# Scores of the first three steps placed among the value projections of an attention and FFN block

### What does this kernel compute?

```python
h = concat([patches @ W.T + b + pos, txt], axis=1)          # 8 x 164 x 256
n = layernorm(h)
q, k, v = n @ w_q, n @ w_k, n @ w_v                          # per head, 64 wide
a = softmax(where(causal, q @ k.T / 8, -inf))
h = h + concat_heads(a @ v) @ w_o
n = layernorm(h)
# every linear of the FFN quantizes its activations per row (8 bit) and its weights to -1, 0, 1
out = h + bitlinear(square(relu(bitlinear(n, w_gate))) * bitlinear(n, w_up), w_down)
```

### Which lines change?

Scores of steps 0, 1 and 2 move from after gaps 12, 14 and the first turn to gaps 11, 12 and 13, each with its row maximum, exponential and row inverse. The value projections of tile 2 write to the two `pt_ps` banks instead of `bank_ad`. The image sum moves on VectorE from gap 10 to behind the first row maximum, at gap 11. The FFN transpose group of tile 2 moves from gap 10 to gap 11. The image transposes now also wait for the ScalarE copy of the last value projection.

```diff
@@ FFN_PLAN
-    10: [("turn", 2, 0)],
+    11: [("turn", 2, 0)],
@@
+        v2_banks = [pt_ps[:, 0, :], pt_ps[:, 1, :]]
@@ ScalarE, between(n)
+                        elif n == GAPS - 3:
+                            exps(0)
                         elif n == GAPS - 2:
-                            exps(0)
+                            exps(1)
+                        elif n == GAPS - 1:
+                            exps(2)
                         elif n == GAPS:
                             img_copies()
-                            exps(1)
@@ ScalarE, turn(i)
                         if 0 < i < TURNS:
-                            exps(2 * i)
+                            if i > 1:
+                                exps(2 * i)
                             exps(2 * i + 1)
@@ ScalarE, copies of the values
-  nc.scalar.activation(v_txt[:, t - 1, cols], v_banks[half], ACT.Copy).then_inc(a_free, 1)
+  nc.scalar.activation(v_txt[:, t - 1, cols], (v_banks, v2_banks)[t - 1][half], ACT.Copy).then_inc(a_free, 1)
@@ TensorE, between(n)
                         if n == IMG_GAP:
                             image_scores()
+                        elif n == GAPS - 2:
+                            scores(1)
                         ...
-                        if n == GAPS - 2:
+                        if n == GAPS - 3:
                             scores(0)
                         elif n == GAPS - 1:
+                            scores(2)
                             image_transposes()
-                        elif n == GAPS:
-                            scores(1)
@@ TensorE, image_transposes()
                         pe.wait_ge(img_ready, unit.after(1, 1))
+                        taken("a", ("v", 2, 1))
@@ TensorE, scores(j)
                         if j == 1:
-                            taken("a", A_ORDER[-1])
+                            taken("a", ("v", 1, 1))
@@ TensorE, turn(i)
                         if i < TURNS:
-                            scores(2 * i)
+                            if i > 1:
+                                scores(2 * i)
                             scores(2 * i + 1)
@@ TensorE, value projections
-                            if n > 0:
-                                taken("a", ("v", V_ORDER[n - 1], half))
+                            if t == 1:
+                                taken("a", ("v", 0, half))
+                            elif t == 2:
+                                taken("d", ("img", 0))
                             else:
                                 taken(*(("a", ("k", PAIRS - 2)), ("d", ("q", PAIRS - 2)))[half])
-                            products(v_banks[half][0:ROWS[t], :], ...
+                            products((v2_banks if t == 2 else v_banks)[half][0:ROWS[t], :], ...
@@ VectorE, between(n)
+                        elif n == GAPS - 2:
+                            row_inverse(0)
+                            row_max(1)
+                        elif n == GAPS:
+                            image_copies()
+                            row_inverse(2)
                         ...
-                        if n == IMG_GAP + 2:
+                        if n == GAPS - 3:
+                            row_max(0)
                             image_sum()
-                        elif n == GAPS - 2:
-                            row_max(0)
                         elif n == GAPS - 1:
-                            row_inverse(0)
-                        elif n == GAPS:
-                            row_max(1)
-                            image_copies()
                             row_inverse(1)
+                            row_max(2)
@@ VectorE, turn(i)
                         if i < TURNS:
-                            row_max(2 * i)
+                            if i > 1:
+                                row_max(2 * i)
                             row_max(2 * i + 1)
...
-                            if k < STEPS:
+                            if 2 < k < STEPS:
                                 row_inverse(k)
```

More of the change, by code:

```diff
@@ L1166, in one_pass @@
                         for half in range(2):
-                            if n > 0:
-                                taken("a", ("v", V_ORDER[n - 1], half))
+                            if t == 1:
+                                taken("a", ("v", 0, half))
+                            elif t == 2:
+                                taken("d", ("img", 0))
                             else:
                                 taken(*(("a", ("k", PAIRS - 2)), ("d", ("q", PAIRS - 2)))[half])
-                            products(v_banks[half][0:ROWS[t], :], lambda h, c: x_halves[h][:, c, TILE_COLS[t]],
+                            products((v2_banks if t == 2 else v_banks)[half][0:ROWS[t], :], lambda h, c: x_halves[h][:, c, TILE_COLS[t]],
                                      lambda h, c: v_halves[h][:, c, half * BANK:(half + 1) * BANK]).then_inc(a_full, 1)
```

### What did one profiled run look like?

The page is one execution under the profiler, slowest core; times in us unless marked ns, Lnnn a source line. Parts: engine busy times, 40 slices in busy tenths (PEclk is TensorE's granted clock), DMA queues, the critical chain, the costliest instruction groups (busy, mean ns, idle before and its releaser), DMA issues.

```text
span 355.0 us, 7734 instructions
## 1 busy us (share of the span) xinstructions
PE 308.8 (87%) x2823; PEld 250.6 (71%) x2830; DVE 242.3 (68%) x721; ACT 174.3 (49%) x476; POOL 97.3 (27%) x189
## 2 busy tenths in 40 slices
PE   0891896889999998899999989899999998999475
PEld 0881895667799876677898757678998576789133
DVE  1578277448858869378588784786788746866993
ACT  1552646576621565467314655664146655641461
POOL 3035050035511012355210113453100144440121
PEclk9996598999999999999999999999999999999785
DMA  8978100010000001100000001000000020000001
GB/s 226 339 240 297 50 2 0 7 29 2 3 3 0 2 1 33 40 3 2 2 2 1 1 17 51 10 1 4 2 0 2 2 63 10 3 3 0 0 3 38
DMA packets 14550, 13.23 MB, mean 37 GB/s; under 512 B 5232, under 2 KB 13856, under 8 KB 14512
## 3 DMA queue, kind: packets, MB, share of 16 engines
q1 hardware_dynamic: 13016, 10.75, 9.7%
q10 hardware_dynamic: 1496, 1.98, 1.9%
HBM read 10.21 MB, written 1.34 MB: 33 GB/s over the span
## 4 chain that ended last, share of the span: by engine, by line
PE 54%; issue 14%; DVE 10%; POOL 9%; ACT 3%; POOLq 0%; DVEq 0%
PE bank_ad L894 8%; PE pt_ps L894 7%; PE y_ps L1141 6%; PE pt_ps L913 5%; PE pt_ps L1119 5%; PE s_ps L946 4%; PE y_ps L1144 4%; PE s_ps L913 4%; PE s_ps L1099 3%; POOL p_txt_n L745 3%; DVE amax L1272 2%; PE bank_ad L1099 2%; PE pt_ps L1120 2%; POOL wo_lo L728 2%; DVE late L1276 1%
## 5 line engine op out<-in xcount | busy, mean ns | idle before, releaser
L745 POOL TENSOR_TENSOR p_txt_n<-late,row_inv 128x256 f32<-128x256 f32 x64 | 39.2, 613 | 58.3 <-DVE row_inv L1390 58.3
L836 ACT ACTIVATE late<-s_ps,neg_max 128x164 f32<-128x164 f32 x64 | 24.9, 393 | 23.1 <-DVE neg_max L1384 23.1
L1400 DVE COPY late<-pt_ps 128x256 f32<-128x256 f32 x64 | 26.3, 411 | 7.5 <-PE pt_ps L1120 6.7
L1141 PE MATMUL y_ps<-pt_img,v_bd 72*64 72x164 f32 x256 | 30.3, 315 | 0.0
L845 ACT ACTIVATE y_hi<-y_ps 128x328 fp32r<-128x328 f32 x32 | 14.2, 445 | 31.1 <-PE y_ps L1144 31.1
L836 ACT ACTIVATE late<-bank_ad,neg_max 128x164 f32<-128x164 f32 x64 | 24.8, 398 | 6.0 <-DVE neg_max L1384 6.0
L1119 PE MATMUL pt_ps<-ident,p_txt_n 128*128 128x128 f32 x128 | 26.0, 291 | 1.6 <-POOL p_img_n L745 1.2
L717 POOL TENSOR_TENSOR amax<-amax,w_coef 128x1 f32<-128x1 f32 (+1 forms) x12 | 2.3, 189 | 89.6 <-DVE late L1276 89.6
L1384 DVE TENSOR_REDUCE neg_max<-s_ps 128x2 f32<-128x328 f32 x32 | 15.8, 494 | 14.2 <-PE s_ps L1104 14.0
L1144 PE MATMUL y_ps<-late,v_txt 128*64 128x128 f32 x256 | 24.9, 272 | 0.0
L1411 DVE TENSOR_TENSOR y_lo<-y_ps,y_hi 128x328 fp32r<-128x328 f32 x32 | 15.8, 493 | 10.9 <-ACT y_hi L845 10.9
(11 more groups left out here) (185 smaller groups left out, 916.6 us busy)
## 6 DMA issues: line engine op xcount, KB each, us to landing
v_bd<-v_img SPq DMA_DIRECT2D x16, 72.0 KB
h_all<-in_txt ACTq DMA_DIRECT2D x2, 512.0 KB, 12.4
qkv_nat<-in_L_attn_w_q SPq DMA_DIRECT2D x1, 1024.0 KB, 14.2
qkv_nat<-in_L_attn_w_k SPq DMA_DIRECT2D x1, 1024.0 KB, 9.5
qkv_nat<-in_L_attn_w_v SPq DMA_DIRECT2D x1, 1024.0 KB, 11.7
late<-in_L_ffn_w_gate SPq DMA_DIRECT2D x1, 1024.0 KB, 5.4
late<-in_L_ffn_w_up SPq DMA_DIRECT2D x1, 1024.0 KB, 9.3
late<-in_L_ffn_w_down SPq DMA_DIRECT2D x1, 1024.0 KB, 11.2
```

Of the source, the lines that this page charges most:

```text
L745: ins = nc.gpsimd.tensor_tensor(dst[:, j % NQ, :, :], probs[:, j % NP, :, cols], row_inv[:, j % NP, :].unsqueeze(2).to_broadcast([P, 2, co ...
L836: ins = nc.scalar.activation(probs[:, j % NP, h, :], score_banks[j % 2][:, h, 0:T], ACT.Exp, bias=neg_max[:, j % NP, h:h + 1], accum_out=r ...
L1141: nc.tensor.matmul(out[rows, :], v_bd[:, s, p, e, :], pt_img[:, j, :], start=True, stop=False, skip_group_check=True)
L1400: nc.vector.tensor_copy(pt_txt[:, k % NT, :], pt_ps[:, k % 2, 0:2 * P])
```

### How fast was the old version?

| what | value |
|---|---|
| time, median of 3 runs | 356.66 us (356.37 to 357.38) |
| the profiled execution | 356.92 us |
| its span in the profile | 355.0 us |
| TensorE matmul busy | 308.8 us (87%) |
| VectorE / ScalarE / GpSimd busy | 242.3 / 174.3 / 97.3 us |
| chain that ended last: TensorE / issue / VectorE / GpSimd / ScalarE | 54% / 14% / 10% / 9% / 3% |

### Did it help?

| what | before | after |
|---|---|---|
| median time (5 runs each) | 356.77 us (356.37 to 357.38) | 348.06 us (347.65 to 352.92) |
| the profiled execution | 356.92 us | 352.45 us |
| its span | 355.0 us | 350.6 us |
| TensorE matmul busy | 308.8 us (87%) | 312.6 us (89%) |
| pass 1, first transposes of a pass to those of the next | 72.60 us | 69.78 us |

A forecast was written before the change was run, and what follows sets the result against it. TensorE was taken as the bound, except in two holes per pass. Holes of 10.6 us less 4.4 kept or new gave 6.2, rounded to 6.5 of 356.66: 350.2 us, between 347.0 and 353.5.

The forecast's parts named there:

- The wait for the cast: FFN tile 2's transposes idle until GpSimd casts the hidden rows; one gap later the cast is over: about 4 us gained.
- The filling of the attention pipeline: Step 3's scores wait for step 1's exponential, held by bank_ad: 4.2 us, plus 1.2 us before transposes, to be filled.
- the 4.4 us that were to be kept or come new: Idle time of TensorE left or new after the change, 4 x 1.1 us, subtracted from the holes.
- holes of 10.6 us: TensorE's idle time: 4.0 + 4.2 + 1.2 = 9.4 us, with some 0.3 us per pass of smaller ones 10.6.
- what the prediction had put at nothing: TensorE's work, claimed to stay the same, so that the change brings only idle time filled.
- the 0.9 us: Steps 4 and 5 wait for step 3's own chain: an estimated 0.9 us of idle left per pass.
- The other term, 0.2 us: Image transposes wait for the last value copy, behind one small transpose and one score group: some 0.2 us lost per pass.
- The strongest way to the other side: Late row maxima hold copies TensorE needs, 2.5 us per pass instead of 1.1: 358 us; chances 0.07 no change, 0.05 slower.

### Why the gain came, and why it was larger than predicted

The main cause is idle time of TensorE that the change fills, in a pass with FFN work in equal parts by its two pieces. Such a pass took 72.60 us before and takes 69.78 us after, at a granted clock of 1.00 both times, and TensorE stood idle for 2.97 us of it before and for 0.46 us after. With the FFN transposes alone moved one gap later a pass took 71.17 us; with the scores moved, and the banks and the image sum with them, but not the FFN transposes, 71.19 us. Three passes at 2.82 us give 8.5 us. The first pass, which has no FFN, gave 0.7 us between its image scores and its first values. Together that is 9.2 us; the medians differ by 8.7 us, 356.77 to 348.06. In the two profiles, from the first transposes of the first pass to the end, it is 320.8 us before and 312.1 us after, 8.6 us less. The half microsecond that is missing lies there in the untouched start of the first pass, from its first transposes to its image scores, for a part of which the granted clock is 0.50: 28.06 us before and 28.55 after, and between 27.65 and 28.55 us in the profiles of the six kernels. That the medians miss it for the same reason is likely, but not shown.

**The direction and the range: right.** The prediction was 350.2 us with a range of 347.0 to 353.5; the median is 348.06 us. The predicted gain was 6.5 us, the measured one 8.7. The prediction's own sum gave 6.2 us; that it went up to 6.5 was rounding without a reason.

**The wait for the cast: right, with nothing to spare.** The prediction took 4 us off for the FFN transposes, three times the 1.32 us for which TensorE stood idle until GpSimd had cast the hidden rows. The experiment with this move alone shortened a pass by 1.43 us, 4.3 us in three passes. That the cast is over once a value group stands before the transposes is true nearly to the point: in pass 2 it ends at 143.49 us and the transposes start at 143.55, the same 0.06 us behind it as before the change, and the load of their weights is still released by the cast. This costs an estimated 0.08 us a pass, from the idle time of the weight loads (0.36 us there, 0.28 us ahead of the next small transpose group, which waits for no other engine).

**The filling of the attention pipeline: the mechanism right.** It said that the scores of step 3 wait for the exponential of step 1, which could only start once the last value group had left its banks, and that this wait goes when steps 0 to 2 pass through VectorE, ScalarE and GpSimd beneath the value projections. In passes 1 to 3 the listed waits for an exponential were 3.1 us and are gone (with only steps 0 and 1 early the one ahead of step 3's scores is gone too), and those for GpSimd's scaling went from 0.9 to 0.6 us. The banks are only the permit: with the second sample's values in the other banks and every instruction at its old place, a pass took 72.97 us, 0.4 us more than before. Why a permit is needed: step 1's scores and the values of sample 2 both used bank_ad, and the program must order a write behind the readers of its bank. The Trainium skill, page PSUM — Partial Sum Buffer, section PSUM bank collisions raise a hardware error, says to guard PSUM with semaphores by bank and group of 32 partitions, or more simply by bank, and not by address. No run here lets two engines meet in one bank, so none shows it.

**The step that failed: the 4.4 us that were to be kept or come new.** The prediction had summed holes of 10.6 us and set 1.1 us per pass against them, 0.9 us for steps 4 and 5 waiting on step 3 and 0.2 us for the image transposes waiting on the last value copy. In the trace, a pass with FFN keeps 0.32 us (a gap of 0.12 us ahead of step 5's scores and 0.20 us ahead of the transposes of step 3), and the first pass 0.46 us (0.21 ahead of the image transposes and 0.25 ahead of the transposes of step 3). That makes 3 x 0.32 + 0.46 = 1.4 us instead of 4.4.

With 1.4 in it, the prediction's sum would have been 10.6 - 1.4 = 9.2 us, just what the passes show, but that this fits so well is in part luck. Idle time of TensorE fell by 2.51 us in each of the three passes and by 0.90 us in the first (from 2.47 to 1.57 us between its image scores and its first values), 8.4 us in all. So the holes of 10.6 us were taken some 0.8 us too large. As much came from what the prediction had put at nothing: the busy time of TensorE, 0.31 us less in each of the three passes and 0.18 us more in the first. Why it fell is open.

The term that was mis-sized is the 0.9 us, for which the prediction gave no working. After step 3's scores start at 151.91 us in pass 2 come two groups of transposes and the scores of step 4, and these end at 153.91; the exponentials of step 3 end at 153.98 us, and step 5's scores start at 154.03. Of the 2.1 us of that chain all but 0.12 us is covered by TensorE's own work, and step 4's scores show no wait at all. The other term, 0.2 us, had the cover right: a small transpose group and a score group. It came true in the first pass, which has only the score group there, with 0.21 us. In the other three the two groups take 0.93 us, from 149.11 to 150.04, and no wait is listed. The copy ends at 149.90, 0.14 us ahead, and 0.14 us was also the distance in the first pass, where TensorE waited for the copy; so the cover is just enough. With the scores of step 2 put back behind the image transposes the wait came out: 0.50 us there and 0.24 us ahead of step 4's scores, and the pass took 70.50 us, 0.72 more.

**The strongest way to the other side did not occur.** It was that exponentials between the copies on ScalarE would hold copies that TensorE needs, for 2.5 us a pass. After the change TensorE's waits in passes 1 to 3 list no ScalarE instruction at all.

What was not tried is the move of the image sum on VectorE by itself. Steps 0 and 1 placed early, with that move, are worth the remainder: 72.97 us with the banks alone, less 1.43 us for the FFN transposes, is 71.54, and 70.50 us were measured with all but step 2, so 1.0 us a pass, if the parts add up here too. How this divides between the scores and the image sum is open.

### What carries over to other kernels?

At the start of a software pipeline, look at what the full engine waits for in its first turns, and move the first steps into the stage ahead, where the helper engines have room; a buffer shared with that stage is often what forbids it, and changing it alone brings nothing (here it cost 0.4 us a pass). When such a move is priced, count the waits that remain only after the engine's own work between issue and use is laid against the chain: here that was most of the difference between 4.4 and 1.4 us. A wait that has gone from the list may still be just covered: look at how far the start lies behind what released it, before and after. With kernels whose total time scatters by more than the effect, compare the length of one repeated stage in the traces: the two parts, whose total times spread over 4 to 5 us, added up to within 0.02 us.

### What did the runs show of the hardware that was not expected?

The same preparation code took 34.25 us in the profile of the kernel before and 38.48 us in the one after, and total times scatter by as much (351.66 to 356.34 us with the FFN transposes alone moved). The difference lies on TensorE. The 24 products of the patch embedding, first before, then after (shortest, median, longest in ns, then first and last start):

```profile
L382 PE MATMUL ps<-x_t,tok_t x24: 406/406/510, 14.4 to 20.0; 128*128 128x288 f32 x24
```

```profile
L382 PE MATMUL ps<-x_t,tok_t x24: 406/574/846, 15.6 to 24.3; 128*128 128x288 f32 x24
```

In the slower execution the products start 0.48 us apart from the second (16.27 us) to the thirteenth (21.55 us), and 0.24 us apart from the fourteenth (21.84 us) on; in the faster one they are 0.24 us apart from the second on. The 24 small transposes ahead of them took 3.08 us against 1.94. So TensorE ran them at half the pace up to 21.5 us. Ahead of its first matmul it had been idle for 9.2 us, against 9.0 us in the other. The granted clock reads 1.00 in this stretch in both profiles, so the rows do not show a change between the levels of 1.2 and 2.4 GHz. The Trainium skill, page TensorE: Matmul & The Clock Gate, section What's actually happening, says that half rate is the default state and that activity releases the full one, and that the point of release varies from run to run, by 500 ns either way. The doubled distances are what that would look like, but the granted clock of these rows does not confirm it. On the size the traces do not agree: both executions start their matmuls at 9.0 to 9.2 us, and one is at the full pace by 12.5 us, the other only behind 21.5 us. What sets the moment was not tested.
